# A three-layer transformer block on eight cores: joined maxima, moved adapter steps, a reordered first norm, and half the routing inputs ahead of the last turns

### What does this kernel compute?

```python
# layer A: 32 heads of 32, causal, plus 10 adapter keys and values
scores = where(causal, rope(q) @ rope(k).T / sqrt(32), -inf)
y = softmax(scores) @ v
y = y + (gating * softmax(rope(q) @ ak.T / sqrt(1024))) @ av
x = x + y @ w_proj.T                       # q, k, v from layernorm(x)
# feed-forward: base product and 8 experts of rank 16
logits = layernorm(x) @ W_router.T + b_router
h = layernorm(x) @ lora_A                  # 8 x 16 columns
x = x + layernorm(x) @ W_base.T + b_base + (h * sparsemax(logits)) @ lora_B
# layer B: 8 heads of 16, not causal; then the same feed-forward again
```

### What does the change do?

Four things. The maxima of the second half of a row's keys take the maximum of the first half as their initial value, so that the joining operation goes; the maxima come in another order. In the last group the gate is multiplied in by GpSimd and the adapter's values are cleared by ScalarE in two parts. The first norm loads its first tile by itself and takes statistics and low parts in another order. The first half of the logits and hidden columns of the first feed-forward layer is issued ahead of the last two turns of its norm.

```diff
@@ -80,8 +80,9 @@
         order = ((0, 1), (7, 1), (1, 1), (6, 1), (2, 1), (5, 1), (3, 1), (4, 1), (0, 0), (3, 0), (1, 0), (2, 0))
         self.main = [(t, max(t * P, h * HALF), (h + 1) * HALF) for t, h in order]
-        order = ((4, 1), (5, 1), (6, 0), (7, 0), (7, 1), (6, 1), (3, 0), (1, 0), (4, 0), (0, 0), (5, 0), (2, 0))
-        self.max = [(t, h * HALF, min((h + 1) * HALF, (t + 1) * P), t if h == 0 else 4 + t) for t, h in order]
+        order = ((0, 0), (1, 0), (4, 0), (5, 0), (6, 0), (2, 0), (7, 0), (5, 1), (7, 1), (4, 1), (3, 0), (6, 1))
+        self.max = [(t, h * HALF, min((h + 1) * HALF, (t + 1) * P), t if h or t < 4 else 4 + t) for t, h in order]
+        self.first_part = {t: order.index((t, 0)) for t in range(4, 8)}
         self.n = len(self.main)
         self.items = self.n + 1
@@ -443,10 +444,38 @@
                 act.wait_ge(ln_tr, TT * i + s + 1)
                 act.copy(norm_to(i, 0, s), norm_bank(s, alone)).then_inc(ln_hi, 1)
-            if i == 0 and 1 <= t <= tiles:
+
+        def act_first_norm_step(act, t):
+
+            if t == 0:
+                act_first_norm_root(act, 0)
+            if 1 <= t <= TT:
                 act.wait_ge(ln_shift, t)
+                if t >= 3:
+                    act.wait_ge(ln_tr, t - 2)
                 act.activation(xn[:, (t - 1) % 2, :], X[:, t - 1, :], ACT.Identity, bias=rs[:, 3, t - 1:t],
                                scale=rs[:, 2, t - 1:t]).then_inc(ln_xn, 1)
+            if t + 1 < TT:
+                act_first_norm_root(act, t + 1)
+            if t >= 2:
+                act.wait_ge(ln_tr, t - 1)
+                act.copy(norm_to(0, 0, t - 2), norm_bank(t - 2, True)).then_inc(ln_hi, 1)
+
+        def act_first_norm_root(act, t):
+
+            act.wait_ge(ln_stat, LN_STAT * (t + 1))
+            act.activation(rs[:, 1, t:t + 1], rs[:, 0, t:t + 1], ACT.Sqrt).then_inc(ln_root, 1)
+
+        def dve_first_norm_step(dve, t):
+
+            if 1 <= t <= TT:
+                dve_norm_scale(dve, 0, t - 1)
+            for ahead in ((0, 1) if t == 0 else (t + 1,)):
+                if ahead < TT:
+                    dve.wait_ge(*((x_first, 16) if ahead == 0 else (x_ld[ahead // 2], 16)))
+                    dve_norm_statistics(dve, 0, ahead)
+            if t >= 3:
+                dve_norm_lo(dve, 0, t - 3, True)
         def pe_norm_step(pe, i, t, alone=False):
@@ -477,7 +506,10 @@
         def sp_start(sp):
-            sp_load_x(sp, x_in.rearrange("(t p) c -> p t c", p=P))
+            rows_by_tile = x_in.rearrange("(t p) c -> p t c", p=P)
+            sp.dma_start(X[:, 0, :], rows_by_tile[:, 0, :]).then_inc(x_first, 16)
+            sp.dma_start(X[:, 1, :], rows_by_tile[:, 1, :]).then_inc(x_ld[0], 16)
+            sp_load_x(sp, rows_by_tile, (1, 2, 3))
             sp_a_weights(sp, 0, 0)
             sp.dma_start(at_raw[:], adapter).then_inc(at_in, 16)
@@ -516,7 +548,7 @@
             for t in range(TT + 2):
-                act_norm_step(act, 0, t, alone=True)
+                act_first_norm_step(act, t)
                 if t in FIRST_WEIGHTS_AT:
                     act_a_weights_hi(act, 0, FIRST_WEIGHTS_AT[t])
@@ -526,10 +558,8 @@
             dve.wait_ge(c_set, 8)
             dve.tensor_copy(ident16[:], ident[:])
-            for t in range(TT + 2):
-                if t < TT:
-                    dve.wait_ge(x_ld[t // 2], 16)
-                dve_norm_step(dve, 0, t, alone=True)
+            for t in range(TT + 3):
+                dve_first_norm_step(dve, t)
             dve.wait_ge(at_hi, 1)
             dve.tensor_tensor(at[:, :, 32:], at_raw[:], raw(at[:, :, 0:AK]), ALU.subtract).then_inc(at_lo, 1)
@@ -579,7 +609,7 @@
             if i == 1 and not (first and v == 1):
                 n = turn_index(j, last)
-                pe.wait_ge(SA.m_ready, 4 * g + j)
+                pe.wait_ge(SA.max_used, HA.items * (4 * g) + max_index(j - 1, HA.n - 1, first) + 1)
                 pe.wait_ge(SA.max_used, HA.items * (4 * g) + n - 1)
                 pe.transpose(max_bank(n)[0:TT, 0:P], m_part[:, (j - 1) % 2, 0:TT], ident[:]).then_inc(SA.max_ready, 1)
@@ -617,15 +647,14 @@
             scores, to = max_bank(n)[:, 0:k1 - k0], m_part[:, j % 2, col:col + 1]
             if k1 == (qt + 1) * P:
+                least = LOWEST
+                if k0:
+                    least = m_part[:, j % 2, 4 + qt:5 + qt]
+                    dve.wait_ge(SA.max_used, HA.items * hb + max_index(j, HA.first_part[qt], first) + 1)
                 dve.tensor_tensor_reduce(out=scores, in0=scores, in1=mask_max[:, HALF - (k1 - k0):HALF], scale=1.0,
-                                         scalar=LOWEST, op0=ALU.add, op1=ALU.max, accum_out=to).then_inc(SA.max_used, 1)
+                                         scalar=least, op0=ALU.add, op1=ALU.max, accum_out=to).then_inc(SA.max_used, 1)
             else:
                 dve.tensor_reduce(to, scores, AX.X, ALU.max).then_inc(SA.max_used, 1)
-            if i == HA.n - 1:
-                lo, n2 = 4, 4
-                dve.wait_ge(SA.max_used, HA.items * hb + n + 1)
-                dve.tensor_tensor(m_part[:, j % 2, lo:lo + n2], m_part[:, j % 2, lo:lo + n2],
-                                  m_part[:, j % 2, 8:8 + n2], ALU.max).then_inc(SA.m_ready, 1)
         def sp_max_rows(sp, g, h, last=False):
@@ -1542,10 +1570,8 @@
                 dve.wait_ge(ad_exp, t + 1)
                 dve.tensor_reduce(total, e, AX.X, ALU.add).then_inc(ad_sum, 1)
-                dve.wait_ge(ad_sum, 2 * t + 1)
-                dve.reciprocal(total, total).then_inc(ad_sum, 1)
-                dve.wait_ge(ad_sum, 2 * t + 2)
-                dve.tensor_scalar(inv, total, gate[:, 0:1], None, ALU.mult).then_inc(ad_rec, 1)
+                dve.wait_ge(ad_sum, t + 1)
+                dve.reciprocal(inv, total).then_inc(ad_rec, 1)
             t = ad_tile(k, AD_LO)
             if t is not None:
@@ -1571,8 +1597,12 @@
             return full, short
+        ZERO_AT = (7, 8)
+
         def act_adapter(act, k):
+            if k in ZERO_AT:
+                act_adapter_zero(act, ZERO_AT.index(k))
             t = ad_tile(k, AD_EXP)
             if t is not None:
@@ -1596,12 +1626,13 @@
             act.copy(xt[0][:, g, :], y_sum[:, g, :]).then_inc(ad_hi, 1)
-        def pool_adapter_zero(pool):
-
-            for j in range(4):
-                pool.wait_ge(SA.stk_in[j], 96 * G)
-            pool.wait_ge(asc_out, 16 * G)
-            pool.memset(raw(av[:]), 0.0).then_inc(av_zero, 1)
+        def act_adapter_zero(act, s):
+
+            if s == 0:
+                for j in range(4):
+                    act.wait_ge(SA.stk_in[j], 96 * G)
+                act.wait_ge(asc_out, 16 * G)
+            act.activation(av[:, s], ident[:].unsqueeze(1).broadcast_to([P, G, P]), ACT.Copy, scale=0.0).then_inc(av_zero, 1)
         def pool_adapter(pool, k):
@@ -1609,6 +1640,8 @@
                 e, inv = a_e[:, t % 2, :, :], a_s[:, t % 2, 2, :]
                 pool.wait_ge(ad_rec, t + 1)
+                pool.tensor_scalar(inv, inv, gate[:, 0:1], None, ALU.mult).then_inc(ad_gate, 1)
+                pool.wait_ge(ad_gate, t + 1)
                 pool.tensor_tensor(e, e, inv.unsqueeze(2).broadcast_to([P, NH, AK]), ALU.mult).then_inc(ad_p, 1)
             g = av_group(k, 3)
@@ -1858,21 +1891,28 @@
                 dve_norm_step(dve, d.norm, t)
-        def pe_lora_in(pe, f, x_t, n, first_bank):
-
-            for bank, cols in lora_banks(first_bank, n, "logits"):
+        def pe_lora_in(pe, f, x_t, n, first_bank, halves=(0, 1)):
+
+            logits, hidden = (lora_banks(first_bank, n, what) for what in ("logits", "h"))
+            for half in halves:
+                if half >= len(logits):
+                    continue
+                last = half == len(logits) - 1
+                bank, cols = logits[half]
                 pe.wait_ge(ln_lo, TT * (2 * f + 1) + cols.stop // P)
                 for c in range(CC):
...
                     mm = pe.matmul(bank[0:NE], lg[:, c, 0:NE], x_t[1][:, c, cols], start=False, stop=c == CC - 1,
                                    skip_group_check=True)
-            mm.then_inc(f_lg, 1)
-            for bank, cols in lora_banks(first_bank, n, "h"):
+                if last:
+                    mm.then_inc(f_lg, 1)
+                bank, cols = hidden[half]
                 for c in range(CC):
                     for m, (a, x) in enumerate(PRODUCTS):
                         mm = pe.matmul(bank, la[a][:, c, :], x_t[x][:, c, cols], start=c == 0 and m == 0,
                                        stop=c == CC - 1 and m == 2)
-            mm.then_inc(f_h, 1)
+                if last:
+                    mm.then_inc(f_h, 1)
         def pe_turn_logits(pe, f, tiles, bank):
@@ -1896,9 +1936,7 @@
         def pe_ffn(pe):
-            pe.wait_ge(f_lo, 2)
-            pe.wait_ge(SD.added, 2 * TT)
-            pe_lora_in(pe, 0, xt, T, 4)
+            pe_lora_in(pe, 0, xt, T, 4, (1,))
             pe_dense(pe, FFN)
@@ -1959,6 +1997,10 @@
```

(13 more changed lines are left out.)

### What does the profiler show before the change?

The page is one execution under the profiler, slowest core; times in us unless marked ns, Lnnn a source line. Parts: engine busy times, 40 slices in busy tenths (PEclk is TensorE's granted clock), DMA queues, the critical chain, the costliest instruction groups (busy, mean ns, idle before and its releaser), DMA issues.

```text
span 1080.0 us, 14969 instructions; the slowest of 8 cores (1072.2 to 1080.0 us)
## 1 busy us (share of the span) xinstructions
PE 994.5 (92%) x4824; PEld 768.2 (71%) x4824; DVE 761.6 (71%) x1834; ACT 570.0 (53%) x1175; POOL 403.8 (37%) x443
## 2 busy tenths in 40 slices
PE   2999999999999999999999868899979999999868
PEld 1776777777777777777777545678866888876647
DVE  7767878878878788788788889744672336728752
ACT  4526777777677677777677746822022011217610
POOL 3124646647557557457465131500240000024310
PEclk9999999999999999999999967989999999998969
DMA  8052134343342433433332543255002021125001
GB/s 255 1 127 79 50 84 109 89 100 85 97 100 77 104 101 95 99 74 98 93 90 70 126 122 116 88 177 196 30 1 78 1 78 78 59 65 140 26 1 39
DMA packets 39468, 94.44 MB, mean 87 GB/s; under 512 B 13502, under 2 KB 14558, under 8 KB 39390
## 3 DMA queue, kind: packets, MB, share of 16 engines
q1 hardware_dynamic: 39102, 92.43, 31.1%
q0 software_dynamic: 288, 1.05, 0.3%
HBM read 47.09 MB, written 10.44 MB: 53 GB/s over the span
## 4 chain that ended last, share of the span: by engine, by line
PE 70%; DVE 16%; issue 3%; ACT 3%; DMA 2%; SPq 2%; POOL 2%; ACTq 0%; DVEq 0%
PE banks L854 16%; PE banks L1936 14%; PE banks L733 9%; PE banks L593 5%; PE banks L681 5%; DVE prob L709 3%; PE banks L460 2%; PE banks L2170 2%; DVE banks L620 2%; PE banks L2275 2%; PE banks L1926 2%; SPq L645 1%; PE banks L2244 1%; PE banks L880 1%; PE banks L1873 1%
## 5 line engine op out<-in xcount | busy, mean ns | idle before, releaser
L693 ACT ACTIVATE banks<-banks 128x512 f32<-128x512 f32 (+3 forms) x384 | 184.1, 479 | 121.5 <-PE banks L681 111.6
L854 PE MATMUL banks<-xt_hi,wq 128*128 128x512 f32 x672 | 235.6, 398 | 1.2 <-DVE vst L979 1.2
L709 DVE TENSOR_TENSOR prob<-banks,prob 128x512 fp32r<-128x512 f32 (+3 forms) x384 | 210.7, 549 | 16.2 <-ACT prob L702 16.0
L733 PE MATMUL banks<-prob,vst 128*66 128x512 f32 (+3 forms) x768 | 204.4, 349 | 9.1 <-ACT y_out L748 8.2
L702 ACT CAST prob<-banks 128x512 fp32r<-128x512 f32 (+3 forms) x384 | 185.0, 482 | 8.7
L666 POOL TENSOR_SCALAR_AFFINE_SELECT prob<-prob 128x256 fp32r<-128x256 f32 x224 | 99.9, 447 | 220.0 <-DVE prob L709 219.3
L620 DVE CUSTOM_DVE_ANT_0 banks<-banks,mask_max 128x128 f32<-128x128 f32 (+3 forms) x256 | 127.8, 500 | 52.8 <-PE banks L593 51.1
L593 PE MATMUL banks<-kst,qst 96*128 96x512 f32 (+3 forms) x384 | 140.3, 365 | 10.3 <-DVE m_part L620 4.5
L733 PEld LDWEIGHTS banks<-prob,vst 128*66 128x66 f32 x768 | 101.8, 141 | 63.0 <-DVE prob L709 13.3
L681 PE MATMUL banks<-qst,kst 98*128 98x512 f32 (+3 forms) x384 | 139.2, 363 | 7.7 <-DVE prob L709 7.1
L854 PEld LDWEIGHTS banks<-xt_hi,wq 128*128 128x128 f32 x672 | 124.8, 189 | 22.9 <-issue 1.4
(11 more groups left out here) (272 smaller groups left out, 1750.8 us busy)
## 6 DMA issues: line engine op xcount, KB each, us to landing
wq_raw<-w_qkv_dram SPq DMA_DIRECT2D x24, 512.0 KB, 3.6
X<-x_in_dram SPq DMA_DIRECT2D x8, 1024.0 KB, 9.4
qst<-srcq_hi SPq DMA_DIRECT2D x64, 128.0 KB, 2.3
kst<-srck_hi SPq DMA_DIRECT2D x64, 128.0 KB, 2.4
w_raw<-w_base_dram SPq DMA_DIRECT2D x12, 512.0 KB, 5.5
qst<-srcq_lo SPq DMA_DIRECT2D x32, 128.0 KB, 2.3
kst<-srck_lo SPq DMA_DIRECT2D x32, 128.0 KB, 2.4
y<-y_out SPq DMA_DIRECT2D x64, 64.0 KB, 2.1
```

Of the source, the lines that this page charges most:

```text
L693: act.activation(scores, scores, ACT.Exp, scale=SCALE_A).then_inc(SA.exp_done, 1)
L709: dve.tensor_tensor(phl[1][:, u % HA.ring, 0:q1 - q0], main_bank(u)[:, 0:q1 - q0], raw(phl[0][:, u % HA.ring, 0:q1 - q0]), ALU.subtract).t ...
L733: mm = pe.matmul(y_bank_a[:, q0 - half * HALF:q1 - half * HALF], vst[:, kt, value_slot(g, j), :], phl[s][:, u % HA.ring, 0:q1 - q0], start ...
L854: mm = pe.matmul(o, a, x, start=start, stop=stop)
```

### How fast was the old version?

| what | value |
|---|---|
| time, median of 3 | 1082.46 us (1082.01 to 1083.19) |
| time of the profiled execution | 1082.07 us |
| its span on the slowest core | 1080.0 us |
| TensorE busy | 994.5 us (92%) |
| VectorE busy | 761.6 us (71%) |
| ScalarE busy | 570.0 us (53%) |
| GpSimd busy | 403.8 us (37%) |
| chain that ended last | TensorE 70%, VectorE 16% |

### What was expected?

The prediction took TensorE to set the end nearly everywhere and priced the change where it waits. Border 5.7, last group 5, middle groups 1 and start 1 made about 12.7 us: 1070 us, 1062 to 1078 eight times in ten.

### What happened to the run time?

New time over old: 0.982, so faster.

The changed kernel takes 1063.12 us (1062.2 to 1063.92), the kernel before 1082.49 us in the same comparison: a ratio of 0.982, 95% interval 0.9803 to 0.9837, so 19.4 us less. In some executions the cores of one die or of both show a lower granted clock throughout and the whole takes some per cent longer; every time in this document is a median without these. The profiled execution took 1063.92 us; its slowest core (core 4; before, core 2) spans 1062.2 us, the others 1056.6 to 1059.4.

The account below looks back on a forecast made before the run.

Parts of the forecast that it names:

- 28 joins leave VectorE, 9 us in all, but TensorE idles only 8 us there for any reason: 1 us: Middle groups: removing the joins frees 9 us of VectorE, but TensorE's 8 us of idle time limits the gain to 1 us.
- The border, 5.7 us forecast: Between projection and feed-forward: half the logit and hidden matmuls fill a 28.7 us hole, leaving 23 us; gain about 5.7 us.
- the two guesses in the sum: At the border: two turns take about 2 us, and rounding the last tile some 3 us.
- The last group, 5 us forecast: Last group, chain through VectorE: work taken off it gains about 5 us, as TensorE, busy 50.68 of 60 us, limits next.
- Eight gate products of 0.99 us: Last group: the change takes eight gate products, priced at 0.99 us each, away from VectorE.
- some 9 us of VectorE: Last group: VectorE time removed, from eight gate products of 0.99 us and four joins of 0.31 us.
- The start, 1 us forecast: Kernel start: new order hides the root's round trip, but tile 3's low part comes hardly sooner; gain 1 us.
- The rival, 0.3 us more for each masked maximum that starts from a column, and 1090 us: Attention groups: 128 such maxima add 38 us of VectorE against 10 saved, so about 1090 us; slower overall had chance 0.06.

### Why was the prediction right in sign and short in size?

The main cause of the measured outcome is the join of two maxima, a VectorE operation of 128 x 4 values that the change takes away: 8.1 of the 19.4 us. With the joins put back alone, in the new order of the maxima, the kernel took 1071.2 us for 1063.1; with the old order and no joins 1062.9. The next two are the border to the feed-forward layer (5.5 us in the trace; undone alone, 1067.4 us) and the adapter steps of the last group (4.0 us in the trace; undone alone, 1065.2 us). By the span of the median core, joins, border, adapter steps and the separate load of the first tile are worth 8.1, 5.0, 3.9 and 1.1 us when they are put back one at a time, 18.1 of the 18.2 us of the whole change; the new order of the first norm was not undone, so a part of this agreement is luck. The forecast was 1070 us, faster, between 1062 and 1078; the time is 1063.1, near the lower end of that range.

- **The step that failed: "28 joins leave VectorE, 9 us in all, but TensorE idles only 8 us there for any reason: 1 us".** Measured for the middle groups: 8.1 us over the first seven. It failed twice. First in the price: a join was taken as 0.31 us, the mean of five joins late in the layer of which one was held up; in five middle groups twenty joins took 676 ns each, because most are held while GpSimd works. In the kernel before, on the slowest core, 21 of 32 overlapped GpSimd at 0.82 us, the other 11 took 0.163 us; the 28 took 18.4 us in all, not 9. Second in the reading of TensorE's share: busy time was taken as work. Over five groups with the same matmuls (1857 and 1856) its busy time fell from 372.54 to 368.77 us while its idle time fell from 6.76 (379.30 less 372.54) to 3.93 us (372.70 less 368.77). Of the 6.6 us gained (379.30 to 372.70), 3.8 stood in the row as busy.
- **How the joins cost time.** A join comes at the end of a head, and at two of a group's four heads TensorE's next scores wait for what VectorE does behind it. In the row-by-row timeline a join of 1.19 us ended with GpSimd's 1.28 us subtraction, and TensorE then waited 0.35 us for the low part behind it. With the joins put back, the waits for low parts and for the row of maxima came back, 1.7 and 0.8 us in five groups; without them both are gone. VectorE's total is not the measure: the kernel with the old order, no joins and no initial values (it leaves the second half's maximum of tiles 4 to 7 out) has 3.9 us less of it in five groups and the same time. The Trainium skill, "SBUF — State Buffer", section "Who interferes with whom", says that a VectorE instruction with two SBUF inputs contends with a GpSimd instruction that reads SBUF, and that the one that comes second is blocked until the first is done. The trace agrees: 0.163 us alone, up to 1.20 us behind GpSimd. How much of the cost is the hold, and how much the join as such, can be read from the kernel with the joins put back, against the changed one. In each of the first six groups a join of 0.92 us costs nothing; one of 1.19 us costs 0.64 us and one of 0.44 us costs 0.36. In the seventh group the last two are not held and cost 0.17 and 0.21 us in the same places. So some 0.6 of the 1.0 us per group is the hold and 0.4 the join as such, as far as the seventh group, which has less work besides (72.7 us for 74.5), can be compared.
- **The border, 5.7 us forecast:** 5.5 measured by the medians (29.2 to 23.7 us). The mechanism was right, and so were the two guesses in the sum: two turns took 1.8 us for 2, the rounding of the last tile 3.5 for 3. What the forecast did not name is the clock: before, every core spent 6.8 us of this stretch at the lower level (1.2 GHz); after, six of the eight spent none, and 2.4 of the 5.5 us are the same matmuls at the full clock. On the other two, 3.4 us remain; on the slowest core eight matmuls behind the hole that is left took 0.39 to 0.43 us each for 0.23.
- **The last group, 5 us forecast:** 4.9 measured, but the terms were wrong. "Eight gate products of 0.99 us" was a mean over five, of which one took 2.63 and one 1.61 us; the usual product of the gate takes 0.241 us. With the gate's product alone back on VectorE, the last group's stretch grew by 3.2 us, with the clearing back on GpSimd as well by 4.0. Part of this is a product held behind GpSimd's work, 3.16 us in one case in which an addition and the clearing stood one after the other; another part, some 1.6 us, is TensorE at the lower clock for 20.5 us of the stretch in place of 13.7. The four joins are worth 0.2 us there (56.6 for 56.4 us). So the term came right by luck: some 9 us of VectorE, too high by a mean that two held products made, was cut to 5 with no price for the clock.
- **The start, 1 us forecast:** 2.3 measured at the first scores. With the first tile loaded together with the second again the time was 1063.9 us, no difference that can be told from noise; which part the order and which the load gave stays open.
- **The rival, 0.3 us more for each masked maximum that starts from a column, and 1090 us:** 67 ns (552 for 485), and no cost in time.
- **Not forecast:** 1.4 us more between the last group and the end of the projection. This is where the lower clock fell: in both kernels' traces the stretch takes 118.7 us on cores that have none of it, 120.3 with 3.4 us and 120.6 to 121.6 with 6.8; before, two cores had none, two 3.4 and four 6.8 us, after, two had 3.4 and six 6.8. With the border alone undone, which changes nothing up to there, five of eight had none. So it differs between executions, and that the change causes it is not shown. The 1.0 us more behind the border was not followed up.

### What carries over to other kernels?

The time of a tiny VectorE operation with two SBUF inputs was set here by what GpSimd did at that moment, not by its size: look at the minimum and the maximum of its row, not at one mean. What it costs the kernel depends on its place: a held join of 0.92 us cost nothing, one of 1.19 us in front of something that TensorE waits for cost 0.64. There, fold it into an operation that exists anyway. TensorE's busy share, 98% here, did not bound what a removed wait was worth; compare the busy time of the same matmuls with and without the wait. And a hole at a border of two stages can be filled with work whose inputs were ready before the hole began: half of such work gained 5.5 of 29 us, partly because TensorE then kept its full clock.

### What did the runs show of the hardware that was not expected?

- A VectorE product of 128 x 32 values by a column (the gate's) took 0.241 us as a rule, and 3.16 us when it began during a 2.36 us addition of GpSimd with a 1.80 us clearing behind it: it ended with the second of the two, not between them. On another core of the same execution it took 3.97 us in the same way. The Trainium skill, "SBUF — State Buffer", section "Who interferes with whom", says that a VectorE operation in a 2-port mode contends with GpSimd and that whichever comes second is blocked, and names this kind of operation among those that can enter such a mode. That the product was held until GpSimd was done agrees; that this one ran in such a mode no run here shows; and that a second GpSimd instruction was through before it goes beyond the rule.
- The hold differs between the cores of one execution: the kernel before showed a product of over 2.6 us on three of eight cores (2.63, 3.35 and 3.63 us) and at most 0.60 us on the others. The last group's stretch took 62.9 to 63.8 us on these three and 58.4 to 62.0 us on the others.
- An initial value from a column costs a masked maximum with an accumulated result 67 ns against a constant in the last groups, and 59 to 80 ns at each of the four widths from 128 to 512 columns in the middle ones.
